# A gated cross-attention and quantised MLP block on one core: the attention output is normalised right behind the first row maximum, and gate and up's second half stands between the two halves of the transposes

## The edit

Only the order of calls in three `body` functions changes, and the waits that the new order needs.

- **PE.** `gate_up(c, 1)` stands between `shifted_t(c, 0)` and `shifted_t(c, 1)`. `out_natural` moves ahead: in A in front of `scores(t, 1)` and `inputs_t`, in B in front of `inputs_t`. In A `scores(t + 1, 0)` stands before `project_v`. `values(c, 1)` stands before `values(c, 0)`.
- **DVE.** In A `shift(c)` moves from behind the first row maximum to behind `y`, so the normalisation follows the first maximum directly. In B `norm_stats` moves behind `y`.
- **POOL.** `quantise` moves in front of `add_bias` (A) and of `first_norm` (B).

```diff
@@ PE
                 def values(c, half):
-                    if half == 0:
-                        pe.wait_ge(v_ok, c.even + 2)
-                        if c.projects:
-                            pe.wait_ge(q_cp if c.s == 0 else k_cp, c.pair(0))
+                    pe.wait_ge(v_ok, c.even + 2)
+                    if c.projects:
+                        pe.wait_ge(q_cp if c.s == 0 else k_cp, c.pair(0))
                     pe.wait_ge(p_ok[half], c.tile(0))
@@ PE body, section A (c.s == 0); in B out_natural stands behind scores(c.t, 1)
                     if c.ffn:
                         quant_t(c)
+                    if c.outp:
+                        out_natural(c)
                     if c.attn:
                         scores(c.t, 1)
                     if c.projects:
                         inputs_t(c)
-                    if c.outp:
-                        out_natural(c)
...
                     if c.attn:
                         shifted_t(c, 0)
-                        shifted_t(c, 1)
                     if c.ffn:
                         gate_up(c, 1)
-                    if c.projects and c.s == 0:
-                        project_v(c)
+                    if c.attn:
+                        shifted_t(c, 1)
                     if c.ahead:
                         scores(c.t + 1, 0)
+                    if c.projects:
+                        project_v(c)
                     if c.attn:
-                        values(c, 0)
-                        values(c, 1)
+                        values(c, 1)
+                        values(c, 0)
@@ ACT
                 def values(c):
+                    act.wait_ge(pv_mm[0], c.tile(0))
                     act.wait_ge(pv_mm[1], c.tile(0))
@@ DVE body, section A
                         top(c, 0)
-                        shift(c)
                     if c.outp:
                         out_natural(c)
...
                     if c.down:
                         result(c)
+                    if c.attn:
+                        shift(c)
                     if c.outp:
                         residual(c)
```

More of the change, by code:

```diff
@@ L626, in body @@
                 def body(c):
[L627 to L632, removed]
-                    if c.outp:
-                        out_natural(c)
[L635 to L648, removed]
-                        shifted_t(c, 1)
-                    if c.ffn:
-                        gate_up(c, 1)
-                    if c.projects and c.s == 0:
-                        project_v(c)
-                    if c.ahead:
-                        scores(c.t + 1, 0)
@@ L864, in body @@
                 def body(c):
-                    if c.attn:
-                        top(c, 0)
-                        shift(c)
[L868 to L888, removed]
+                    if c.s == 0:
+                        if c.attn:
+                            top(c, 0)
+                        if c.outp:
+                            out_natural(c)
+                        if c.attn:
+                            top(c, 1)
+                        if c.outp:
+                            out_t(c)
+                        if c.down:
+                            result(c)
+                        if c.attn:
+                            shift(c)
+                        if c.outp:
+                            residual(c)
+                        if c.norm:
+                            norm_stats(c)
+                        if c.ffn:
+                            gated(c, 0)
+                        if c.norm:
+                            first_norm(c)
+                        if c.outp:
+                            row_scales(c)
+                        if c.ffn:
+                            gated(c, 1)
+                            hidden_scales(c)
+                    else:
+                        if c.attn:
+                            top(c, 0)
+                            shift(c)
+                        if c.outp:
+                            out_natural(c)
+                        if c.attn:
+                            top(c, 1)
+                        if c.outp:
+                            out_t(c)
+                        if c.down:
+                            result(c)
+                        if c.norm:
+                            norm_stats(c)
+                        if c.outp:
+                            residual(c)
+                        if c.ffn:
+                            gated(c, 0)
+                        if c.norm:
+                            first_norm(c)
+                        if c.outp:
+                            row_scales(c)
+                        if c.ffn:
+                            gated(c, 1)
+                            hidden_scales(c)
```

98 lines of the change are left out of this document (83 added, 15 removed).

## The program it belongs to

```python
x = x + jnp.tanh(g_xattn[0]) * _L0_xattn_ref(_layernorm(x, axis=-1), ctx_1024, ctx_1024, ...)
x = x + jnp.tanh(g_ffn[0]) * _L0_ffn_ref(_layernorm(x, axis=-1), w_gate, w_up, w_down)
# in the first:   softmax(where(causal, q @ k.T / sqrt(16), -inf)) @ v, heads side by side, @ Wo.T + bo
# in the second:  _bitlinear(silu(_bitlinear(x, w_gate)) * _bitlinear(x, w_up), w_down)
# _bitlinear:     round(x * 127 / rowmax|x|) against round(w / mean|w|), scaled back
```

## The kernel as it stood

| | |
|---|---|
| median of 3 runs | 1965.05 us (1960.25 to 1965.21) |
| the profiled execution: time, span | 1962.15 us, 1960.4 us |
| PE, DVE, ACT, POOL busy | 83%, 79%, 61%, 58% of the span |
| TensorE's granted clock, mean | 0.981 of full speed |
| one section B, one section A in the middle | 14.79 us, 14.20 us |

### Profiler output for the unedited kernel

One profiled execution on the slowest core, in us unless ns is written; L12 is line 12 of the kernel. 1 busy time (PEld: TensorE's weight loads), 2 busy tenths in 40 slices (PEclk: granted clock), 3 DMA queues, 4 the chain that ended last, 5 costly groups with the idle time before them and its releaser, 6 DMA issues.

```text
span 1960.4 us, 46062 instructions
## 1 busy us (share of the span) xinstructions
PE 1632.6 (83%) x15942; PEld 1290.6 (66%) x15942; DVE 1557.0 (79%) x3481; ACT 1203.0 (61%) x2505; POOL 1129.2 (58%) x1756
## 2 busy tenths in 40 slices
PE   3788888888888888888888888888888888888874
PEld 2666666666667667666666666666766766666652
DVE  4388888888888888888888888888888888888884
ACT  2366666666666666666666666666666666666652
POOL 3456666656655565665565665665556556566531
PEclk8799999999999999999999999999999999999996
DMA  3654554555545545555455455554554555545520
GB/s 105 98 82 76 84 88 74 89 83 81 88 76 86 85 74 91 81 81 90 74 85 86 74 89 83 80 89 76 86 86 74 91 81 80 91 74 86 81 41 11
DMA packets 116598, 158.32 MB, mean 81 GB/s; under 512 B 14608, under 2 KB 66960, under 8 KB 116368
## 3 DMA queue, kind: packets, MB, share of 16 engines
q1 hardware_dynamic: 115088, 155.24, 49.7%
q10 hardware_dynamic: 1280, 0.14, 0.0%
HBM read 37.88 MB, written 16.78 MB: 28 GB/s over the span
## 4 chain that ended last, share of the span: by engine, by line
DVE 39%; PE 39%; issue 13%; ACT 5%; POOL 2%; DVEq 0%; DMA 0%; POOLq 0%; SPq 0%; ACTq 0%
PE psum L508 11%; DVE row_max L759 11%; PE psum L572 9%; PE psum L600 8%; DVE sm L828 8%; PE psum L542 5%; DVE gu L782 4%; DVE h L786 4%; ACT th L684 4%; PE psum L616 3%; DVE st L853 2%; DVE row_rcp L772 2%; DVE o_n L775 1%; DVE sm L833 1%; PE psum L532 1%
## 5 line engine op out<-in xcount | busy, mean ns | idle before, releaser
L935 POOL TENSOR_SCALAR hq<-h,sm 128x1024 f16<-128x1024 f32 x128 | 143.2, 1119 | 337.9 <-DVE sm L838 337.9
L759 DVE TENSOR_REDUCE row_max<-psum 128x8 f32<-128x1024 f32 x256 | 310.9, 1214 | 19.1 <-PE psum L500 18.7
L669 ACT ACTIVATE s_low<-psum,row_max 128x128 f32<-128x128 f32 x1024 | 278.7, 384 | 33.6 <-DVE row_max L759 33.6
L676 ACT ACTIVATE prob_t<-psum 128x1024 f32<-128x1024 f32 x256 | 261.7, 1023 | 5.7 <-PE psum L508 1.7
L782 DVE SCALAR_TENSOR_TENSOR gu<-th,psum 128x512 f32<-128x512 f32 x256 | 174.7, 682 | 112.1 <-ACT th L684 112.1
L684 ACT ACTIVATE th<-psum,sm 128x512 f32<-128x512 f32 x256 | 182.8, 714 | 108.7 <-PE psum L600 108.7
L508 PE MATMUL psum<-ident,s_low 128*128 128x128 f32 x2048 | 245.1, 273 | 0.0
L500 PE MATMUL psum<-k_stk,q_stk 96*128 96x256 f32 x1024 | 188.6, 306 | 62.8 <-DMA q_stk<-q_t 62.8
L915 POOL TENSOR_SCALAR xc<-x,ln 128x256 f32<-128x256 f32 x128 | 61.3, 479 | 302.4 <-DVE ln L807 302.4
L508 PEld LDWEIGHTS psum<-ident,s_low 128*128 128x128 f32 x2048 | 227.5, 141 | 0.0
L500 PEld LDWEIGHTS psum<-k_stk,q_stk 96*128 96x128 f32 x1024 | 137.8, 189 | 119.5 <-issue 106.9
(11 more groups left out here) (122 smaller groups left out, 3736.7 us busy)
## 6 DMA issues: line engine op xcount, KB each, us to landing
k_stk<-k_t SPq DMA_DIRECT2D x384, 128.0 KB, 4.4
q_stk<-q_t SPq DMA_DIRECT2D x192, 256.0 KB, 5.7
c_in<-in_ctx SPq DMA_DIRECT2D x64, 256.0 KB
x_in<-in_x SPq DMA_DIRECT2D x64, 256.0 KB
out<-y SPq DMA_DIRECT2D x128, 128.0 KB
g_nat<-in_L_ffn_w_gate SPq DMA_DIRECT2D x1, 1024.0 KB, 8.7
g_nat<-in_L_ffn_w_up SPq DMA_DIRECT2D x1, 1024.0 KB, 11.2
g_nat<-in_L_ffn_w_down SPq DMA_DIRECT2D x1, 1024.0 KB, 13.0
```

What stands on the lines that cost most here:

```text
L669: last = nc.scalar.activation(s_low[:, HPC + n, :], S_B[1][:, n * P:(n + 1) * P], ACT.Identity, bias=row_max[:, HPC + n:HPC + n + 1])
L676: nc.scalar.activation(prob_t[:, HPC * half:HPC * (half + 1), :].rearrange("p h k -> p (h k)"), S_B[half], ACT.Exp).then_inc(p_ok[half], 1)
L759: nc.vector.tensor_reduce(out=row_max[:, HPC * half:HPC * (half + 1)], in_=S_B[half].rearrange("p (h k) -> p h k", k=P), axis=AX.X, op=ALU ...
```

## Forecast, written ahead of the run

The prediction took a cycle of DVE, PE, then ACT and DVE as the bound, with PE's tail next. Pairs falling from 28.99 to 28.80 us save 12 us over 62 pairs, from 1962.15 to 1950 us; range 1915 to 1983.

## Timing with the edit

New time over old: 0.9896, so faster.

The changed kernel takes 1942.03 us (median of 4 runs, 1940.42 to 1945.09) against 1962.78 us (4 runs, 1960.25 to 1965.21): a ratio of 0.9896, interval 0.9875 to 0.9917, so 20.8 us or 1.0% faster. The forecast was 1950 us with a range of 1915 to 1983.

What follows compares the result with a forecast made beforehand.

Steps and rivals of the forecast that it cites:

- The walk along PE's tail from A to B: Sum of start differences on PE from gate and up in A to that in B: 14.54 us against 14.79.
- Gate and up gains 0.23 us, held by `h`: PE's second gate and up skips eight transposes but waits for the first half's `h`, so it gains only 0.23 us.
- DVE's saving never shows: DVE is free earlier for `y`, but `y` comes when `down` ends, some 5.1 us behind the first row maximum as before.
- POOL's edits cost nothing: POOL's reordering is free, having slack between its last small scale and the next `hq`; its 58% share is lowest.
- The transfer ties the loop: The `q_stk` DMA ties PE's scores to B's first row maximum, 11.96 us behind it; wait 0.38 us, not 0.93.
- The unknown term: Switch from `out_natural` to mask matmuls on PE in A: 0 to 0.27 us, taken as 0.2.
- The size: A pair of sections falls from 28.99 to 28.80 us, 12 us over 62 pairs, giving 1950 us.
- The slower rival: PE's tail costs more, 0.27 us per matmul-kind switch at three places: pair 29.03 to 29.3 us, 1968 to 1982; chance 0.27.
- The much faster rival: DVE's freed time counts in full: 1.2 to 1.4 us a pair, 1875 to 1888 us; chance 0.12 in whole or half.

Runs made afterwards that it cites:

- e2: The kernel before with one edit, gate and up's second half between the two halves of the transposes: 1934.51 us, ratio 0.985.
- e4: The changed kernel with DVE's order as before (subtraction behind the first row maximum in A, statistics ahead of `y` in B): 1944.43 us, ratio 0.99.
- e3: The changed kernel with the transposes of `o_raw` (`out_natural`) back behind the input's transposes in both sections: 1903.45 us, ratio 0.9693.
- e13: e9 with one more edit, POOL splitting the keys ahead of `quantise` in B: 1881.85 us, ratio 0.9586.
- e5: The changed kernel with POOL's order as before, `add_bias` (A) and `first_norm` (B) ahead of `quantise`: 1943.57 us, ratio 0.9907.
- e8: e3 with the first half of `project_v` moved in front of the second gate and up in A: 1902.66 us, ratio 0.9697.
- e10: e3 with the queries split earlier on POOL, `project_v` left whole: 1903.96 us, ratio 0.9702.
- e9: e3 with both edits, half of `project_v` ahead of the second gate and up in A and the queries split earlier on POOL: 1895.44 us, ratio 0.966.
- e12: The changed kernel with `project_v` ahead of `scores(t + 1, 0)` in A again: 1940.28 us, ratio 0.989.
- e1: The changed kernel with gate and up's second half back behind both halves of the transposes, in both sections: 2003.21 us, ratio 1.0201.
- e11: e1 with the queries split earlier on POOL: 1917.89 us, ratio 0.9767.

## Review

### Why the prediction was right

The walk along PE's tail from A to B held term by term. From gate and up in A, predicted and measured starts in B: the transposes of xq 5.25 and 5.28 us (994.15 to 999.43), the input's 6.87 and 6.84, `h_t` 8.06 and 8.00, `down` 9.14 and 9.09, the residual 11.82 and 11.78, the next gate and up 14.54 and 14.51.

- **Gate and up gains 0.23 us, held by `h`: right.** Its wait for `h` stands in the profile in both sections, 0.5 us and not the 0.7 foreseen, and e2 shows 0.20 and 0.23 us a section.
- **DVE's saving never shows: right for this kernel.** `y` waits 0.42 us for `down` in both sections, and e4 shows no difference. By their traces it shows in e3 and e13.
- **POOL's edits cost nothing: right**, e5.
- **The transfer ties the loop: right.** The wait was foreseen at 0.38 us and is 0.31 in the pair shown and 0.45 on average; e8, e10 and e9 show it as an interaction, of 8 us.
- **The unknown term: its source was misread.** I took the 0.27 us between 0.95 and 0.68 for a price. The 0.68 is short by the record and not by the engine: `project_v`'s first matmul is recorded 0.03 us behind the fourth of gate and up, where those stand 0.22 apart, and its twelve last 1.77 us, where they last 1.59 behind the scores (996.90). Gate and up takes 0.88 us until transposes start (994.15 to 995.03), and eight transposes take 0.97 us until the masks start (995.03 to 996.00) where eight take 0.87: the step into mask matmuls costs 0.10 us. From the transposes of `o_raw` to the masks in A it is 0.59 us (1013.64 to 1014.23), and to the input's transposes in B 0.44 (1000.55 to 1000.99). The 0.15 us between them are this 0.10 and a slower start behind the wait (0.66 us for the four in place of 0.60). I took 0.2.
- **The size: right by pairs, partly by luck.** The pair was foreseen at 28.80 us and is 28.79 on average. The pair shown is 0.14 us shorter than the sum, 0.11 of it from the transposes of `o_raw` to the input's (1013.64 to 1015.13, 1.49 us where I had 1.60) and 0.03 at `q_stk` (11.93 us behind B's first row maximum where I had 11.96). In most other pairs that first scores matmul starts later, 12.02 us by the median, so two small errors cancel. The 8 us between 1950 and 1942 lie elsewhere. From the first to the last first row maximum the two profiled executions differ by 13.6 us (1839.35 and 1825.82), where I had 12. Behind the last one they differ by 3.9 us (55.55 and 51.64), which I had put at nothing. And the changed kernel's median is 3.1 us under its profiled execution (1942.03 and 1945.09).
- **The slower rival: its price was wrong.** It put 0.27 us each on the scores in front of `project_v` and on `project_v` in front of the values. e12 shows 0.01 us for the two together. The Trainium skill, TensorEngine Tiling (Array Packing), Key Properties, says that a change of tiling mode drains TensorE; this case's traces show a cost of some 0.1 us in front of the mask matmuls of 64 rows, and none between matmuls of 96 and of 128 rows. The values, in matmuls with 32 columns, cost 0.09 us to enter: the scores take 0.67 us until they start (1003.61 to 1004.28, before) and 0.58 until `project_v` starts (996.32 to 996.90, after). The old order and the new have each of the two costly steps once, so the new one adds nothing.
- **The much faster rival: its mechanism is real, but not in this kernel.** It asked for ACT's `h_t` in time, and the change itself makes it late. In e13, with `o_raw`'s transposes back, `project_v` split and POOL's order changed, `h_t` is in time: `y` comes 0.64 us earlier in B, where the rival had 0.65, the pair is 27.70 us (984.62 to 1012.32), 1.29 less than before, where it had 1.2 to 1.4, and the time of 1881.85 us lies within its 1875 to 1888.

What I did not see is that one part of the change works against the rest. I had written that the transposes of `o_raw` "now stop PE in front of everything else", and counted them in, but did not ask what the sum would be without them. So I counted DVE's saving out, where it was only covered.

The loop's remaining length in e13 was not taken apart. Why e1's clock falls behind some waits and not behind others of the same length stays open.

### What to carry to other kernels

When several engines run close to the bound, walk the next-longest path through the edit before believing a saving: here the engine that was freed was no longer the one that decided, until another edit let it decide again. A part that tests as worth nothing may be covered by another part of the same change, so test it again without that part. An instruction that waits for another engine belongs behind the work of its engine that does not wait, above all behind the scores and transposes that the next stage needs. And a wait that is "only" a third of a microsecond can hide two edits that each do nothing alone: look for the transfer whose start is tied to the other end of the loop, and start it earlier.

### What the hardware showed that was not expected

In e1 TensorE was busy 84% to 87% of each 100 us, and yet its granted clock fell to half behind single idle times of 1.58 to 1.90 us, 16 times between 200 and 1900 us, for 3.4 to 10.2 us each. The pairs took 29.53 us on average where their median was 28.97, some 35 us over 62 pairs. Idle times of the same length, up to 1.79 us, left the clock at full 42 times. Kernels whose regular longest idle time of PE was 1.18 us (the kernel before and e11, in front of the transposes of `o_n`; single ones reached 1.5 us) kept 1.00 between 100 and 1800 us. So in e1 the longer wait of PE cost more through the clock (some 35 us) than gate and up's old place did by itself (some 12).
